# Feature stage and attention stage in one program block

### What is the reference?

```python
def _softmax_kernel(x, R):
    n = jnp.sqrt(jnp.sum(x * x, axis=-1, keepdims=True))
    x = x / jnp.maximum(n, 1e-06)
    p = jnp.einsum('...d,ed->...e', x, R)
    feats = jnp.concatenate([jnp.sin(p), jnp.cos(p)], axis=-1)
    return feats / math.sqrt(F)
...
q = q * cos + _rotate_half(q) * sin          # k alike; k and v repeated for 16 heads
qp = _softmax_kernel(q, rand_matrix)
kp = _softmax_kernel(k, rand_matrix)
kv = jnp.einsum('bhsf,bhsd->bsfd', kp, v)    # over the heads, token by token
out = jnp.einsum('bhsf,bsfd->bhsd', qp, kv)
return out.reshape(b, s, HID) @ Wo.T + bo
...
x = x + _layernorm(_L0_attn_ref(_layernorm(x, axis=-1), ...), axis=-1)
x = x + _layernorm(_L0_ffn_ref(_layernorm(x, axis=-1), ...), axis=-1)
```

### What does the change do?

Feature stage and attention stage become one program block. The attention stage's buffers lie over those of the feature stage in SBUF and PSUM, so that its first steps wait for the last use of what lay there, by semaphores. The first keys and the first block of queries and values are fetched during the last eight feature slots. The last block's keys and values are projected in the first sweep (both sweeps now have 64 slots), so that its value weights aren't loaded a second time at the end. The feature slots after the last product ("tail", nine of them) are done by each engine between steps of attention tiles. Weight pieces from the second sweep on, and a few in the first, are fetched by ScalarE's DMA queue a slot ahead, not by SyncE's. There is one more buffer for the residual rows (4 for 3) and one fewer for feature stages (10 for 11). The order of the weights changes with it: the first half of the query weights goes into region a, the second half into region b.

```diff
-    K_LAST = (blocks - 1) * SLOTS
-    SWEEP = K_LAST + K_TILES
-    V_LAST = SWEEP + blocks * Q_TILES
-    ALL = V_LAST + TILES
...
+    SWEEP = blocks * SLOTS
+    ALL = 2 * SWEEP
...
+            turn = [ps(f"turn{b}", [P, KT // 2, P]) for b in range(2)]
+            mm = [None] * MM_BANKS
+            for b in (2, 0, 1):
+                mm[b] = ps(f"mm{b}", [P, TOK_BLOCK])
+            norm_ps = ps("norm_ps", [P, TOK_BLOCK])
+            pair_ps = [ps(f"pair_ps{b}", [P, TOK_BLOCK]) for b in range(2)]
...
+        att_ps = [[ps(f"att_ps{b}{r}", [P, 4 * P]) for r in range(2)] for b in range(2)]
+        ctx_ps = [ps(f"ctx_ps{b}", [P, 4 * P]) for b in range(2)]
+        y_ps = [ps(f"y_ps{h}", [P, 512]) for h in range(HALVES)]
+        wo_hi, wo_lo = [region_a[0], region_b[0]], [region_a[1], region_b[1]]
...
-            for part, first in ((1, 0), (2, K_LAST), (3, SWEEP), (4, V_LAST - SLOTS), (5, V_LAST - TILES), (6, V_LAST)):
-                if first <= g < first + 4:
+            for part, first in ((1, 0), (2, SWEEP - TILES), (3, SWEEP), (4, ALL - TILES)):
+                if first <= g < first + TILES:
                     at = part * KT + 2 * (g - first)
                     return (at, at + 1)
+            if ALL <= g < ALL + 2:
+                return tuple(range(5 * KT + 4 * (g - ALL), 5 * KT + 4 * (g - ALL) + 4))
             return ()
+
+        def loads_at(g):
+
+            first = pieces_at(g)[2:] if g < ALL + 1 else pieces_at(g)
+            return first + (pieces_at(g + 1)[:2] if g < ALL else ()) if g >= 1 else ()
...
+        PIECE_FREE = (0, 0, SWEEP - TILES, SWEEP, ALL - TILES, ALL)
+
+        def tail_at(t):
+
+            return range(ALL + 2 * t, min(ALL + 2 * t + 2, ALL + TAIL))
...
+            def load_block(bk):
+                b = bk % 2
+                for e in range(A_UNITS + bk * SLOTS, A_UNITS + (bk + 1) * SLOTS):
+                    stored(e)
+                if bk == 0:
+                    sp.wait_ge(mm_done, ALL - SLOTS)
+                    for c in range(2):
+                        sp.wait_ge(v_stored[c], 16 * blocks * TILES // 2)
+                if bk == 1:
+                    sp.wait_ge(mm_done, ALL)
+                if bk >= 2:
+                    sp.wait_ge(ctx_done, SPT * TILES * (bk - 1))
+                sp.dma_start(qf[b][:], feats[bk, :, KV_HEADS:KV_HEADS + Q_TILES, :]).then_inc(block_in[b], 16)
+                for g in range(KV_HEADS):
+                    sp.dma_start(vg[b][g * GROUP:(g + 1) * GROUP, :, :], v_rows[bk, g]).then_inc(block_in[b], 16)
...
+            for g in range(ALL):
+                slot(g)
+                if g == ALL - SLOTS:
+                    for t in range(2):
+                        load_k(t)
+                    for dst, src in ((own, own_token), (br, router_bias)):
+                        sp.dma_start(dst[:], src).then_inc(own_in, 16)
+                if g == ALL - SLOTS + 1:
+                    load_block(0)
+            for t in range(tiles + 2):
+                if t == 0:
+                    sp.wait_ge(mm_done, ALL)
+                    sp.dma_start(bo[:], o_bias).then_inc(bo_in, 16)
+                for g in tail_at(t):
+                    slot(g)
+                if t == 0:
+                    load_router()
+                    load_block(1)
+                if t + 2 < tiles:
+                    load_k(t + 2)
+                if t >= 2:
+                    store_x1(t - 2)
+                if t % TILES == 0 and 0 < t < tiles - TILES:
+                    load_block(t // TILES + 1)
+                if 1 <= t <= XR:
+                    load_x(t - 1)
+                if 3 <= t and t - 3 + XR < tiles:
+                    load_x(t - 3 + XR)
...
+            for g in range(ALL):
+                slot(g)
+            for g in tail_at(0):
+                slot(g)
+            for t in range(tiles):
+                if t == 0:
+                    for g in tail_at(1):
+                        slot(g)
+                scale_of(t)
+                for g in tail_at(t + 2):
+                    slot(g)
+                residual(t)
...
+            for g in range(ALL + 1):
+                slot(g)
+            dve.wait_ge(own_in, 32)
+            for t in range(tiles + 2):
+                if t < tiles:
+                    for s in (SPT * t, SPT * t + 1):
+                        mask(s)
+                if t == 0:
+                    slot(ALL + 1)
+                if 0 < t <= tiles:
+                    add_bias(t - 1, 0)
+                if t < tiles:
+                    for s in (SPT * t, SPT * t + 1):
+                        context_low(s)
+                if t >= 2:
+                    route(t - 2)
+                if 0 < t <= tiles:
+                    add_bias(t - 1, 1)
+                if t:
+                    for g in tail_at(t):
+                        slot(g)
...
+            def load_piece(i):
+                act.wait_ge(w_lo_done, i - RAWS + 1)
+                act.dma_start(raw[i % RAWS][:], piece_source(i)).then_inc(w_in[i % RAWS], 16)
...
+            for g in range(ALL):
+                slot(g)
+            lay_out(0)
+            for t in range(tiles + 2):
+                tail = tail_at(t)
+                for g in tail if t == 0 else tail[:1]:
+                    slot(g)
+                if t >= 2:
+                    normalise(t - 2)
+                if t + 1 < tiles:
+                    lay_out(t + 1)
+                if t < tiles:
+                    for s in (SPT * t, SPT * t + 1):
+                        context_high(s)
+                if t:
+                    for g in tail[1:]:
+                        slot(g)
...
+                if s == 1:
+                    pe.wait_ge(roped, QK - 1)
...
+                if s == 0:
+                    pe.wait_ge(roped, QK)
+                if s == 1:
+                    pe.wait_ge(rooted, BATCHES)
...
+                if t == 0:
+                    pe.wait_ge(w_lo_done, (5 + h) * KT)
+                    pe.wait_ge(drained, UNITS - 1 + h)
...
+            for g in range(ALL):
+                slot(g)
             for t in range(tiles + 1):
                 if t < tiles:
                     for s in (SPT * t, SPT * t + 1):
                         scores_of(s)
+                if t == 0:
+                    for g in tail_at(t):
+                        slot(g)
```

More of the change, by code:

```diff
@@ L53, in feature_phase @@
     BATCH = 4
+    BATCHES = QK // BATCH
     UNIT_LAG, SCALE_LAG = 2, 5
-    MM_BANKS, STAGES, STACKS, SPREADS, RAWS = 3, 11, 3, 4, 4
-    PIECES = 7 * KT
-    assert K_TILES == TILES == BATCH and Q_TILES == SLOTS and UNITS == 2 * A_UNITS
-    with ExitStack() as ctx:
[L60 to L82, removed]
-        var_eps, neg_half, rstd = small[:, 0:1], small[:, 1:2], [small[:, 2 + b:3 + b] for b in range(2)]
[L84 to L122, removed]
@@ L159, in units_at @@
         def units_at(g):
[L161 to L169, removed]
+            if 0 <= g - K_TILES - UNIT_LAG < K_TILES:
+                n = g - K_TILES - UNIT_LAG
+                return (2 * n, 2 * n + 1)
+            return (g - UNIT_LAG,) if SLOTS + UNIT_LAG <= g < ALL + UNIT_LAG else ()
         def front_at(g):
@@ L174, in front_at @@
                 return g + 1
-            if SLOTS <= g < K_LAST and g % 2 == 0:
+            if SLOTS <= g < SWEEP - SLOTS and g % 2 == 0:
                 return (g // SLOTS + 1) * TILES + g % SLOTS // 2
@@ L274, in _, with stored @@
[L274 to L279, removed]
+            def stored(e):
+                sp.wait_ge(feat_stored[e % STAGES], 16 * (e // STAGES + 1))
+            def load_block(bk):
[13 more added lines that the diff above has]
+                    sp.dma_start(vg[b][g * GROUP:(g + 1) * GROUP, :, :], v_rows[bk, g]).then_inc(block_in[b], 16)
@@ new lines, in load_k, with load_x @@
+            def load_k(t):
+                if t == 0:
+                    sp.wait_ge(turned, blocks * TILES)
+                    for e in range(A_UNITS - STAGES, A_UNITS):
+                        stored(e)
+                if t >= 2:
+                    sp.wait_ge(k_laid, t - 1)
+                first = t % TILES * P
+                sp.dma_start(kraw[t % 2][:], feats[t // TILES, :, 0:KV_HEADS, first:first + P]).then_inc(k_in[t % 2], 16)
+            def load_x(t):
+                if t < XR:
+                    for b in (2 * t, 2 * t + 1):
+                        stored(UNITS - 1 - (UNITS - 1 - b) % STAGES)
+                else:
+                    sp.wait_ge(x1_stored[t % XR], 16 * (t // XR))
+                    sp.wait_ge(scored, t - XR + 1)
+                sp.dma_start(xr[t % XR][:], x_rows[t]).then_inc(x_loaded[t % XR], 16)
@@ L280, in _, with load_router, store_x1, slot @@
+            def load_router():
+                for b in (2 * XR, 2 * XR + 1):
+                    stored(UNITS - 1 - (UNITS - 1 - b) % STAGES)
+                sp.dma_start(wr[:], router).then_inc(router_in, 16)
+            def store_x1(t):
```

(179 more changed lines are left out.)

496 lines of the change are left out of this document (187 added, 309 removed).

### Where does the old version spend its time?

How to read it: one execution, slowest core, us unless ns; L and a number is a source line. 1 busy time by engine, 2 the same in 40 slices (tenths; PEclk the granted TensorE clock), 3 DMA queues, 4 the chain that set the end, 5 groups by cost and what they waited for, 6 DMA issues and landing times. The chain is left out here.

```text
span 3135.3 us, 37554 instructions
## 1 busy us (share of the span) xinstructions
PE 2896.4 (92%) x13822; PEld 2278.7 (73%) x13822; DVE 1740.0 (55%) x2446; ACT 821.0 (26%) x1122; POOL 423.6 (14%) x453
## 2 busy tenths in 40 slices
PE   6999998999997499999838999999996999999995
PEld 5777775666665388888627888888885888888884
DVE  5777767667676377776643444444344344444434
ACT  2333334333343122222113221222224122221211
POOL 0222212111111022222221000000005100000003
PEclk8999998999999699999959999999998999999998
DMA  5566567454443766866223111111114311111111
GB/s 201 175 208 215 196 229 229 138 174 140 145 145 124 187 144 154 165 150 142 74 80 141 47 54 40 53 47 47 54 42 167 121 47 47 46 54 47 47 41 74
DMA packets 241416, 362.71 MB, mean 116 GB/s; under 512 B 53584, under 2 KB 123856, under 8 KB 241296
## 3 DMA queue, kind: packets, MB, share of 16 engines
q1 hardware_dynamic: 231760, 327.54, 35.3%
q0 software_dynamic: 9536, 33.58, 2.9%
HBM read 259.93 MB, written 101.11 MB: 115 GB/s over the span
## 5 line engine op out<-in xcount | busy, mean ns | idle before, releaser
L1366 DVE TENSOR_TENSOR f_acc<-f_o_ps,f_acc 128x512 f32<-128x512 f32 x512 | 346.4, 688 | 243.6 <-PE f_o_ps L1588 243.6
L1570 PE MATMUL f_h_ps<-f_xt_hi,f_w_hi 128*128 128x512 f32 x1024 | 402.8, 393 | 13.7 <-DVE f_xt_lo L1373 13.7
L1588 PE MATMUL f_o_ps<-f_w_hi,f_h_hi 128*128 128x512 f32 x1024 | 401.6, 392 | 13.6 <-DVE f_acc L1366 13.6
L1570 PE MATMUL f_h_ps<-f_xt_lo,f_w_hi 128*128 128x512 f32 x1024 | 400.8, 391 | 0.0
L1588 PE MATMUL f_o_ps<-f_w_lo,f_h_hi 128*128 128x512 f32 x1024 | 400.7, 391 | 0.0
L1570 PE MATMUL f_h_ps<-f_xt_hi,f_w_lo 128*128 128x512 f32 x1024 | 400.6, 391 | 0.0
L1588 PE MATMUL f_o_ps<-f_w_hi,f_h_lo 128*128 128x512 f32 x1024 | 400.4, 391 | 0.0
L1460 ACT ACTIVATE f_w_hi<-f_raw 128x1024 fp32r<-128x1024 f32 x128 | 135.1, 1055 | 915.5 <-DMA f_raw<-in_w 915.4
L389 DVE SCALAR_TENSOR_TENSOR p_stacked<-p_mm,p_bias,p_cs 64x512 f32<-64x512 f32 x384 | 288.0, 750 | 155.5 <-ACT p_squares L456 126.7
L1354 DVE TENSOR_TENSOR f_w_lo<-f_raw,f_w_hi 128x1024 fp32r<-128x1024 f32 x128 | 156.3, 1221 | 334.3 <-ACT f_w_hi L1460 334.3
L335 POOL TENSOR_TENSOR p_stage<-p_stage,p_spread 128x512 f32<-128x512 f32 x128 | 169.2, 1328 | 553.7 <-DMA p_spread<-norm_scratch 536.1
(11 more groups left out here) (186 smaller groups left out, 4594.8 us busy)
## 6 DMA issues: line engine op xcount, KB each, us to landing
f_raw<-in_w SPq DMA_DIRECT2D x128, 512.0 KB, 3.5
p_spread<-norm_scratch SPq DMA_DIRECT2D x256, 128.0 KB, 3.9
feat_scratch<-p_stage SPq DMA_DIRECT2D x128, 256.0 KB, 3.1
p_xt<-in_x SPq DMA_DIRECT2D x32, 512.0 KB, 4.2
h_scratch<-p_h_hi SPq DMA_DIRECT2D x64, 256.0 KB, 4.3
h_scratch<-p_h_lo SPq DMA_DIRECT2D x64, 256.0 KB, 4.5
p_h_hi<-h_scratch SPq DMA_DIRECT2D x64, 256.0 KB, 3.7
p_h_lo<-h_scratch SPq DMA_DIRECT2D x64, 256.0 KB, 4.3
```

Source lines behind the costliest of these rows:

```text
L1366: nc.vector.tensor_tensor(acc[at], o_ps[j % O_BANKS][:], acc[at], ALU.add).then_inc(added, 1)
L1570: last = nc.tensor.matmul(h_ps[b][f][:], a, w, start=(k == 0 and t == 0), stop=(k == KT - 1 and t == 2))
L1588: last = nc.tensor.matmul(o_ps[j % O_BANKS][:], a, b, start=(f == 0 and t == 0), stop=(f == FT - 1 and t == 2))
```

### How long did it take before?

| | |
|---|---|
| time, median of 3 runs | 3135.14 us (3134.76 to 3135.82) |
| the profiled execution's own time | 3137.09 us |
| its span in the profile | 3135.3 us |
| mean granted TensorE clock | 0.959 of full speed |
| busy: TensorE, VectorE, ScalarE, GpSimd | 92%, 55%, 26%, 14% |
| TensorE busy, 1000 to 1060 us | 7.54 of 60 us |
| TensorE busy, 1100 to 1500 us | 400 of 400 us |

### What was expected?

The prediction took TensorE to bound both stages, waiting mainly at their seam. Gains of 38 us (seam waits), 5 us (clock) and 7 us (second sweep's weights) sum to 50 us, so about 3086 us, range 3071 to 3105.

### What happened to the run time?

New time over old: 0.9836, so faster.

The changed kernel takes 3083.42 us (median of 4 runs, 3081.90 to 3085.02) beside 3134.95 us of the kernel before: a ratio of 0.9836, with a 95% interval of 0.9824 to 0.9847. The profiled execution took 3083.82 us, with a span of 3082.0 us and a mean granted clock of 0.97.

What follows compares the result with a forecast made beforehand.

Steps and rivals of the forecast that it cites:

- Waits gone at the seam: Seam of the two stages: TensorE's waits of 55.7 us give way to about 18 us of new ones, gaining 38 us.
- The clock, 5 us: After the seam: the pause leaves the clock at 0.87 for 40 us; shorter pauses should mostly save these 5 us.
- Early fetch and joined block: Seam: one block and a fetch eight slots early remove the 37.4 us wait and shrink the 18.3 us mask wait.
- Weight pieces from another queue, 7 us at the border of the sweeps: Second sweep's start: fetching weight pieces a slot ahead from another queue saves 7 of 11.2 us that TensorE waits.
- its bad case: Seam: 58.7 us of waits replace 55.7, the second sweep saves nothing, ScalarE's issues cost 4 us: some 3142 us; slower 0.04.
- 43 forecast: Seam: the forecast gain up to the fifth attention tile's start, 38 us of waits and 5 us of clock.

### Why was the prediction right, and where its sum was not?

The prediction was 3086 us (3071 to 3105), and the change measured 3083.4 us, 51.5 us faster. The main cause is the one that was forecast: at the seam of the two stages TensorE no longer waits out the end of a program block and a fetch. From the last product to the fifth attention tile the changed kernel needs 74.2 us, the kernel before 112.7: 38.5 us of the 53.3 us between the two spans.

- **Waits gone at the seam: right, by a wrong reason for what's left.** The prediction let 55.7 us of waits, for the first values and the first mask, shrink to 18 us. In this stretch all of TensorE's waits went from 57.9 to 14.6 us: 7.6 for keys, 4.5 for a mask, 2.5 for squares and rope. It took the new waits for waits for norms, but GpSimd's waits for norms hardly changed (63.7 us from 960 to 1110 us, 58.2 before), and no row of TensorE's waits names them. ScalarE's and VectorE's lists made them: the last weight pieces stand in ScalarE's list ahead of the second keys, and in VectorE's ahead of the first masks.
- **The clock, 5 us: not seen.** The pause left the clock at 0.87 for 40 us, and a shorter one was to save most of that. But the changed kernel's clock stands at 0.84 and 0.74 from 980 to 1020 us, and apart from waits its scores, contexts and output products of the seam take 54.8 us, as before (under 1 us of that is the slower pace told of below). With some 5 us of norm and feature products that now come behind the last product, 43.3 us of waits gone make the 38.5 us.
- **Early fetch and joined block: both count.** With the fetch put back behind the last product the kernel took 3101.9 us, 18.5 us more, and the seam 87.9 us. So some 14 of the seam's 38.5 us are the early fetch, and some 25 are left for the block's end gone.
- **Weight pieces from another queue, 7 us at the border of the sweeps: this step failed, though the border gained 14.2 us.** Issued by SyncE again, in the same slots, the pieces made the kernel 8.6 us faster (3074.8 us). ScalarE stood up to 9.6 us at an issue, waiting for VectorE to free a buffer, with its squares behind it; the prediction had set 4 us for ScalarE's issues, and in its bad case alone. The Trainium skill says in "DMA: Bandwidth & Descriptors", section "Issuing engines are not separate DMA queues", that issuing from several engines saves only the time that the sequencer needs to issue; nothing more was gained here, and the wait in front of the issue moved along. The fetch wasn't what the border waited for: in the kernel before ScalarE never waited there for a piece, while VectorE stood 23.6 us for features that GpSimd scales by norms from DRAM, with the low parts of the weights behind them. Of the 14.2 us some 5 are the products that now come behind the last one, and 8.5 are waits of TensorE gone. They came with the rest of the change there, such as the last block's keys and values projected in the first sweep; none of it was tried alone, so this cause stays open. Asking early is nothing new: the kernel before asks for a piece two slots ahead.
- **The start, 0 forecast: a gain of 10.9 us that was overlooked.** The diff moves the first block's stores from slots 1 to 4 to slots 4 to 7. SyncE stood at the first of them from 22 to 42 us with weight pieces and value stores behind it. That move alone in the kernel before made product 8 (the first of the second block) start 11.3 us earlier and the kernel 9.1 us faster (3127.2 beside 3136.3 us).
- **Attention tiles, 0 forecast: a loss of 10.1 us that was overlooked.** The diff allocates small tensors between the weights and everything else. From the fifth tile on, 28 tiles x 0.26 us = 7.3 us of it is the pace of the output products (231 and 236 ns by turns, 227 before). With weights and contexts at the same offset again the tile took 15.21 us as before and the kernel 3073.3 us; 64 or 832 unused bytes in the kernel before brought 15.47 us a tile, 512 bytes did not. Another 2.3 us is one longer tile. There TensorE waits for masks behind residual rows that come late: SyncE asks for them only after 14.59 us of issues for the third block of queries and values. The trace shows this chain; no run took it away.

That the total came so close is in part luck: the two overlooked terms, 10.9 us gained and 10.1 us lost, cancel. The rest was forecast nearly in size: with the 5 us of moved products put back the seam gained 43 us (43 forecast) and the border some 9 (7 forecast), the seam by waits alone, without the clock's 5 us, and the border by another cause than the one named.

### What carries over to other kernels?

Where two stages meet, count what the block's end drains and what the first fetch takes apart from each other: some 25 and 14 us here. Issue a transfer from an engine whose list can afford the wait in front of it, and put a store whose data come late behind what others wait for: the store's place gave 9.1 us, and ScalarE's issues took 8.6. And when tensors are moved in SBUF, look at the start times of back-to-back products again; here it paid to keep weights and the operand that they meet at the same offset modulo 512 bytes (a slice of 128 float32 weights): the version with equal offsets and SyncE's issues, 3064.9 us (ratio 0.9782 to the kernel before), beats both kernels.

### What was not expected of the hardware?

The pace of float32r products of 128x128 by 128x512 depends on where the two operands lie to each other. At a distance of 0 modulo 512 bytes the attention's output products settle at 227 ns each after a few first ones; at 64 and at 320 bytes (832 modulo 512) they stay at 231 and 236 ns by turns, 0.25 to 0.26 us on a tile of 48 products, in two quite different programs, at 100% busy and at the full clock. Other distances weren't tried, and the mechanism isn't known. In the query sweep the changed kernel's slot of 7.570 us came down to 7.555 and not to 7.533 us with equal offsets, so something else takes part there that stays open.
